# Eight rounds written out with constant waits, 12 slots for exponentials, one fc2 weight buffer and new order tables

## The chip, the core and the metric

The kernel runs on one core of one Trainium2 chip. The metric is device time in microseconds (us) of one execution. Engines are named as in the profile: PE is TensorE's matmuls, PEld its weight loads, DVE VectorE, ACT ScalarE, POOL GpSimd, SP SyncE. Each engine takes its instructions in order; engines meet only through semaphores.

## The reference

One block over 4096 tokens of width 256: layernorm, then causal attention with 16 heads of 16, plus a mixture of 8 experts (top 2, 1280 slots each), and the sum.

```python
xn = layernorm(x)
q, k, v = split_heads(xn @ in_proj_weight.T)          # 16 heads of 16
att = softmax(q @ k.T / 4 + causal_mask)
a = (att @ v) @ out_proj_weight.T
gates, idx = top_k(softmax(xn @ wg), 2)               # normalised gates
disp = dispatch(xn, idx, C=1280)                      # (8, 1280, 256)
h = silu(disp @ fc1_w.T + fc1_b)                      # (8, 1280, 1024)
y = h @ fc2_w + fc2_b
f = layernorm(xn + sum(gates * y[slot])) * gamma + beta
out = x + a + f
```

## The kernel before

A first stage normalises x, computes q, k, v and the routing. Then come eight rounds. A round does two heads (one on rows 0 to 63 of the array, one on rows 64 to 127) and one expert. Each q and k is held as a high and a low part, in 48 rows. A last stage gathers the expert rows, normalises, projects and adds.

The queries are cut into 8 chunks of 512 columns, the keys into 32 tiles of 128. A round is made of steps:

- M: one score tile, query tile by 512 keys, for its row maximum. PE line 964 (with 967 and 969 for the mask), then a reduce on DVE, line 1259. 288 in a round. The Ms of chunks 0 to 3 are done a round ahead (`LEAD = 4`).
- R: the negated maxima of a chunk, transposed on PE (878), copied on DVE (1276) and stored by SP with four small DMAs (537) into two extra rows of q.
- S: one transposed score tile with the maximum already subtracted, PE line 986 (masks 990, 992), then the exponential on ACT (816) into a slot of the tile `prob`. 288 in a round.
- V: four exponentials times v, accumulated in PSUM bank 7, PE line 1016; 72 in a round, each 8 matmul records. The exponentials live in `P_SLOTS = 8` slots, taken in rotation; a V frees four.
- O: the finished chunk copied by ACT (822), transposed on PE (878), divided on DVE (1284 to 1288), stored by SP (544).
- X, H, Y: the expert, in 5 slabs of 256 slots. X transposes gathered rows, H is fc1 (PE 1048) with its silu on ACT (833, 837) and POOL (719, 721), Y is fc2 (PE 1062) with its sum on DVE (1300, 1303).

M, S, H and Y use half of the array's rows each, so that a step on one half can run beside a step on the other. V uses all 128 rows and four groups of 32 columns; R, O and X use the whole array.

The order of the steps on PE is a string of letters, searched ahead of time: `FIRST_ORDER` for round 0, `ORDER` for rounds 1 to 6, `LAST_ORDER` for round 7. A letter takes the next step of its kind; a digit behind it is the head or a change of PSUM bank. F stands for the next of X, H and Y, and G for the activation of H. ACT, DVE, POOL and SP walk through the same list.

Round 0 and round 7 are written out. Rounds 1 to 6 are a hardware loop of three passes of two rounds (line 273). In the loop a semaphore's target isn't known when the program is built, so class `Waits` (line 231) keeps it in a register and adds to it ahead of a wait (`reg_add`, line 254). At a round's end PE waits for its own last O and Y and increments `round_done` (lines 1066 to 1068); SP and POOL wait for that before they begin the next round's loads and the copy of v (line 659).

The fc2 weights (1 MB) have two buffers, `w2_sb[0]` and `w2_sb[1]`, filled a round ahead (line 493) with the round's other loads, two of which go out behind each R and O.

Of the kernel before, what the change touches and what calls it, by code (L numbers as in the profile page):

```python
# [13 lines left out]
P = 128  # L14
# [32 lines left out]
P_SLOTS, GROUP = 8, 4  # L47
# [17 lines left out]
    "M0M1M2M3M4M5M6M0M1R2M3M4M5M6M0M1M2M3M4M5M6S0M1S2M3S4S5M6S1M0M2R3M4M6S5M1M0M2VM3S5M4S6M5M1VM0M6S2M3M4S5S1M0M6M2"  # L65
    "M3M5S4M1M0VM4S6M2S3M5M1S6M0S3VS4S6S2R3M5M1M4M0S3M6M2S5O3VM1M5S4S0M6S2S3M4S0M2M1S5M6M3VS0M4M5S2M1M6S0S3M2VM4S0"
    "M5S3M1S6M0S2M3M4M6M5VS2M1M0S3VM4S2S6M3S5S1R0M2S6M4M5S1M3M0VM6M2S1M4M5VS3S1S0M6M2M4M5S3S1S0M6S3M2O1VS4S0M5M3VM6"
    "S2M4S0S1M5M3S6M2M4S0S5M1M3S6VS2M0M5S4S6M1VM3S2S0M4M5M6S1S3M2M0S4VS1M5M3S6M4VM2M0S1S5S6M3M4S1S2VS5R0S6M1M2M3S4"
    "M5VM0M6S1S4F2M3M1M4M5O0VF63S2S1FM4M5FS2S0FM1S4FM2FS5M0M1S4FS2FM5M0VM4GS1F25M0FM6M1FM4FM0GS6FS1M3FS4M6FFM0GM1M3"
    "M4F6GVM0M1VM2M3F40FS6M1FS2S5M3FM6FS1M2S3FM5FM6FF12M3GM5FFM6M3FM4M5GFS6FFS3FM0FS4M6M5M3VVM0M4S6FFS5S3M0FM6FM4M5"  # L70
    "S0S3FM6FFS0M4M3M5VF60FM1S2FM4M3FM5S2S1FS4FS2M3FM1S5FM4M3F2GO5R1VVM4M3S5F21GFM6FM4FM5M3S6FM0S4FS5S3M6FS4S0FM5M3"
    "M6M4S0GVVF50M3S6FM2S4FS6M3FGS4M2FM6S3FM2FFM6M1S4FS2FS3M6M4FM1M2VVS3S6M4S1FM2FFM3S4S6M2S1FFS3S4VM2S6S1S3S0M5VS4"
    "M6S2M1S5S3VM0S6M4M2S1S5VS3S0M6F14M5FS3M2FM0S6FS5M3VS2S6S0FM5FM3FS2M6M5FM0GM3F2O6R5GVVS0M1M3S6F52FS1FFM4S3M0FS6"
    "S4S0S1VFS3S6S4FM0M1FS3GM6M4VVS0F31M6FGM5S4FM0S6FM5FM2FS0S4M5FM6FM2M0VM5M4FS6M2FFS0M5FM4FM6S2S0FFS5S4FS2M6VS0M5"
    "S4S2S1M3VS6S0M5M4S2M3VS1M6F50S4FM2FS3M1M6S4VM2S3M1M4S6FFS3S2FM6M1S4FFGM3M2M6M4F1VM3M2VM5M6F43GS1FS2FM5S0FM6S1"
    "S2FS5S0FM1M6FS2FGM5M1VS0S2S6S5M4M1VM0S4M1S2O6M5S0M4S1R2VGVS6S0M5S1M4F23FS6FS5M0S1M4VM6S5S0S1FM4FM6M5S0S4S1VVS0"
# [106 lines left out]
LEAD_M = TPC * LEAD * (LEAD + 1)  # L183
# [15 lines left out]
def hidden_at(f, w, h):  # L199
    return 4 * f + 2 * w + h  # L200
# [25 lines left out]
Y_STORES = (SLABS + 1) // 2, SLABS // 2  # L226
CONSTS2 = 5 + 2 + 3 + 1 + E + 6
W_LOADS = 16 * 7


class Waits:

    def __init__(self, engine, sem, per_round, start=0, wait=None, per_pass=None, lead=0):
        self.wait = wait or engine.wait_ge
        self.engine, self.sem, self.at = engine, sem, start
        self.base = start + per_round + lead
        self.per_pass = per_pass or 2 * per_round  # L240
        self.reg = engine.alloc_register(f"{engine.engine.name}_{sem.name}_{start}_{engine.bass.next_id()}")
        engine.reg_mov(self.reg, start)
        self.waited = False
# [7 lines left out]
    def move(self, value):  # L251
        if value != self.at:
            assert value > self.at, (self.sem.name, value, self.at)
            self.engine.reg_add(self.reg, self.reg, value - self.at)
            self.at = value

    def begin_loop(self):
        self.move(self.base)
        self.waited = False

    def end_pass(self):
        self.move(self.base + self.per_pass)
        self.at = self.base
        self.waited = False


def rounds(engine, one, waits):


    one(0, 0, 0, FIRST)  # L270
    for w in waits:
        w.begin_loop()
    with engine.Fori(0, ROUNDS // 2 - 1) as n:
        one(2 * n + 1, n, 1, PLAN)
        one(2 * n + 2, n + 1, 2, PLAN)
        for w in waits:
            w.end_pass()
    one(ROUNDS - 1, ROUNDS // 2 - 1, 1, LAST)


def build(nc, x, wqkv, wo, wg, w1, b1, w2, b2, gamma, beta, out):
    with ExitStack() as ctx:  # L282
# [37 lines left out]
        tanh = sb("tanh", [P, 2, CH])  # L320
# [1045 lines left out]
```

## Time and profile before

| | us |
|---|---|
| median of 3 runs | 2249.14 |
| range of the runs | 2245.2 to 2253.01 |
| the profiled execution's own time | 2246.16 |
| its span, first to last instruction | 2244.4 |
| PE busy in the span | 2068.5 (92%) |
| DVE busy | 1694.1 (75%) |
| ACT busy | 1541.1 (69%) |
| POOL busy | 682.8 (30%) |

The page gives the busy time of each engine, the span in 40 slices, the DMA queues, the chain that ended last, and groups of instructions by line. A group's row shows busy time, the mean of one in ns, and the idle time of its engine just before it with what ended most of it. Matmul ends are modelled, so a busy PE says little on how full it is; the starts are better evidence. PEclk (or a number like 0.80 in a table of windows) is the granted TensorE clock as a share of full speed.

### The profile page before, as it was taken

The numbers are of one execution on the slowest core, as the hardware profiler recorded it, in microseconds if no ns is written. First come the engines' busy times: TensorE is split into PE (matmuls) and PEld (weight loads), VectorE is DVE, ScalarE is ACT, GpSimd is POOL, SyncE is SP. The second block draws the span as 40 slices with busy tenths as digits, with TensorE's granted clock in tenths as the row PEclk, the third lists the DMA queues.
The fourth block names the chain that finished last, engine by engine and source line by source line (L and its number), as shares of the span: only waits on it lengthen the run. The fifth ranks groups of instructions, "written<-read, shape, count | busy, mean of one in ns | idle before, by whom it ended". The sixth has DMA issues, their size and how long they took to land. (4 is left out here: it accounts for less than half of the span.)

```text
span 2244.4 us, 56314 instructions
## 1 busy us (share of the span) xinstructions
PE 2068.5 (92%) x17544; PEld 1260.2 (56%) x17544; DVE 1694.1 (75%) x3186; ACT 1541.1 (69%) x3258; POOL 682.8 (30%) x638
## 2 busy tenths in 40 slices
PE   6938999999999999899999999999999999999537
PEld 4524566566656665565656665566566655666125
DVE  5447987878878887688878887788788887786453
ACT  3403778677787788577878778678877887877501
POOL 3066423133303231142303320323123321323663
PEclk9966999999999999899999999899999999999869
DMA  5794210022112211121102211221112211000544
GB/s 184 260 136 35 52 40 16 13 48 46 31 31 47 46 36 30 24 46 36 49 19 43 45 36 30 44 45 37 31 27 42 41 50 31 20 17 14 156 128 154
DMA packets 104327, 124.47 MB, mean 55 GB/s; under 512 B 44818, under 2 KB 80148, under 8 KB 102500
## 3 DMA queue, kind: packets, MB, share of 16 engines
q1 hardware_dynamic: 94948, 101.56, 20.4%
q0 software_dynamic: 9088, 19.22, 3.4%
q8 instruction: 159, 2.61, 0.6%
q14 instruction: 132, 1.08, 0.2%
HBM read 80.30 MB, written 39.92 MB: 54 GB/s over the span
## 5 line engine op out<-in xcount | busy, mean ns | idle before, releaser
L1259 DVE TENSOR_REDUCE part<-bank 128x1 f32<-128x512 f32 (+3 forms) x2304 | 1359.0, 641 | 343.3 <-PE bank L964 256.8
L816 ACT ACTIVATE zone<-bank 128x512 f32<-128x512 f32 (+3 forms) x2304 | 1154.8, 571 | 447.8 <-PE bank L986 259.4
L964 PE MATMUL bank<-k_op,q_op 48*128 48x512 f32 (+3 forms) x2304 | 844.8, 494 | 24.9 <-DMA k_op<-qk_d 15.6
L986 PE MATMUL bank<-q_op,k_op 50*128 50x512 f32 (+3 forms) x2304 | 821.3, 477 | 33.8 <-DMA q_op<-rows 18.5
L1016 PE MATMUL bank<-zone,v_op 128*17 128x512 f32 (+3 forms) x4608 | 570.9, 569 | 4.0 <-ACT zone L816 3.9
L986 PEld LDWEIGHTS bank<-q_op,k_op 50*128 50x128 f32 x2304 | 356.5, 188 | 274.1 <-issue 143.0
L964 PEld LDWEIGHTS bank<-k_op,q_op 48*128 48x128 f32 x2304 | 361.9, 191 | 216.8 <-issue 90.7
L719 POOL TENSOR_TENSOR tanh<-tanh,zone 128x512 f32<-128x512 f32 x160 | 205.1, 1282 | 889.5 <-ACT tanh L837 889.2
L1048 PE MATMUL bank<-slab_xt,w_sb 64*128 64x256 f32 x2560 | 403.6, 384 | 0.3 <-ACT slab_xt L846 0.3
L1062 PE MATMUL bank<-w_sb,zone 64*128 64x256 f32 x2560 | 393.9, 380 | 0.9 <-POOL zone L721 0.9
L1062 PEld LDWEIGHTS bank<-w_sb,zone 64*128 64x128 f32 x2560 | 287.4, 187 | 29.9 <-issue 6.4
L1048 PEld LDWEIGHTS bank<-slab_xt,w_sb 64*128 64x128 f32 x2560 | 289.7, 188 | 25.9 <-DVE part L1259 1.7
L721 POOL TENSOR_TENSOR zone<-tanh,zone 128x512 f32<-128x512 f32 x160 | 204.2, 1276 | 29.0 <-POOL tanh L719 29.0
L1016 PEld LDWEIGHTS bank<-zone,v_op 128*17 128x17 f32 x4608 | 87.2, 96 | 173.3 <-issue 102.7
L833 ACT ACTIVATE zone<-bank,b1h_sb 128x256 f32<-128x256 f32 x320 | 135.3, 481 | 17.4 <-PE bank L1048 16.1
L837 ACT ACTIVATE tanh<-bank,b1h_sb 128x256 f32<-128x256 f32 x320 | 136.6, 493 | 0.0
L693 POOL DMA_INDIRECT slab_x<-xn_d,slot_cur x82 | 79.9, 974 | 161.9 <-PE bank L878 136.8
L967 PE MATMUL bank<-tab_m,eye 64*128 64x128 bf16 x512 | 98.6, 235 | 0.0
L992 PE MATMUL bank<-tab_s,eye 64*128 64x128 bf16 x512 | 91.7, 222 | 0.0
L864 ACT ACTIVATE zone<-bank 128x512 f32<-128x512 f32 x16 | 8.7, 594 | 118.3 <-PE bank L878 118.3
L990 PE MATMUL bank<-tab_s,eye 64*128 64x64 bf16 x512 | 85.4, 206 | 0.0
L969 PE MATMUL bank<-tab_m,eye 64*128 64x64 bf16 x512 | 82.0, 194 | 0.0
(121 smaller groups left out, 1294.7 us busy)
## 6 DMA issues: line engine op xcount, KB each, us to landing
qk_d<-zone SPq DMA_DIRECT2D x16, 1024.0 KB, 5.4
q_op<-qk_d SPq DMA_DIRECT2D x48, 256.0 KB, 6.1
k_op<-qk_d SPq DMA_DIRECT2D x48, 256.0 KB, 6.2
y_d<-y_sb SPq DMA_DIRECT2D x40, 256.0 KB, 2.1
zone<-in_x SPq DMA_DIRECT2D x16, 512.0 KB, 6.9
w_sb<-in_w SPq DMA_DIRECT2D x32, 256.0 KB
w_sb<-in_w SPq DMA_DIRECT2D x8, 1024.0 KB
xn_d<-zone SPq DMA_DIRECT2D x8, 512.0 KB, 8.6
```

What stands on the lines that cost most here:

```text
L719: g.tensor_tensor(tanh[:, m % 2], tanh[:, m % 2], z, ALU.mult).then_inc(gated, 1)
L721: g.tensor_tensor(z, tanh[:, m % 2], z, ALU.add).then_inc(hid_done, 1)
L816: s.activation(prob[:, k % P_SLOTS, off:], bank[plan.bank[x]][:, 0:CH - off], ACT.Exp).then_inc(s_done, 1)
L833: s.activation(hid[(nth * SLABS + f) % 2][:, c8, :], z[:, v * D:(v + 1) * D], ACT.Identity, bias=b1h_sb[par][:, c8:c8 + 1], scale=0.5)
L837: last = s.activation(tanh[:, m % 2, v * D:(v + 1) * D], z[:, v * D:(v + 1) * D], ACT.Tanh, bias=b1h_sb[par][:, c8:c8 + 1], scale=0.5)
L964: last = t.matmul(o[:, 0:w], q_[own, i * P:(i + 1) * P], km[own, j * CH:j * CH + w], start=True, stop=True)
L967: t.matmul(o[:, w - P:w], eye[both, HALF:], tab_m[both, :], start=False, stop=False, skip_group_check=True)
L986: last = t.matmul(o[:, 0:CH - off], k_[own, b * P:(b + 1) * P], q[own, c * CH + off:(c + 1) * CH], start=True, stop=True)
L1016: last = t.matmul(v_bank[VW * quad:VW * quad + OW, off:], v_op[par][:, b, h, :], prob[:, slot, off:], start=grp == 0 and not (c == 0 and b ...
L1048: last = t.matmul(bank[plan.bank["H", f, w, h]][:, v * D:(v + 1) * D], w1_sb[par][own, d % DC, d // DC, (2 * w + v) * P:(2 * w + v + 1) * ...
L1062: last = t.matmul(bank[plan.bank["Y", f, h]][:, j * D:(j + 1) * D], hid[buf][own, c8, j * P:(j + 1) * P], w2_sb[par][own, c8, :], start=c8 ...
L1259: v.tensor_reduce(part[:, h, i, j:j + 1], bank[plan.bank[x]][:, 0:w], AX.X, ALU.max).then_inc(m_free, 1)
```

## The change

All eight rounds are written out on every engine. The registers, the loop and the end-of-round wait on PE are gone; each wait has a constant, and is left out where an earlier one already reached it. `P_SLOTS` goes from 8 to 12, so that up to 12 exponentials may be waiting for their V. The 8 KB a partition for that come from the second fc2 weight buffer. SP now loads the one buffer at the start of each round, when the previous round's M, S and expert steps are counted complete on PE, and PE's first Y of a round waits for the load. The three order strings are new. POOL's copy of v waits for the V steps of the previous round.

```diff
-P_SLOTS, GROUP = 8, 4
+P_SLOTS, GROUP = 12, 4
 FIRST_ORDER = (
-    "M0M1M2M3M4M5M6M0M1R2M3M4M5M6M0M1M2M3M4M5M6S0M1S2M3S4S5M6S1M0M2R3M4M6S5M1M0M2VM3S5M4S6M5M1VM0M6S2M3M4S5S1M0M6M2"
+    "M0M1M2M3M4M5M6M0M1M2M3M4R5M6M0M1M2M3M4M5M6M0M1M2M3S4M5M6S0M1R4S2M0M3S5M6S2M1M5M4M2S0M3M6M1M0M5VM4M2M3M6S1S0S1"
...
 class Waits:
-    def __init__(self, engine, sem, per_round, start=0, wait=None, per_pass=None, lead=0):
...
-        self.reg = engine.alloc_register(f"{engine.engine.name}_{sem.name}_{start}_{engine.bass.next_id()}")
...
+    def __init__(self, engine, sem, wait=None):
+        self.wait, self.sem, self.at = wait or engine.wait_ge, sem, 0
 
     def reach(self, value):
-        if value > self.at or not self.waited:
-            self.move(max(value, self.at))
-            self.waited = True
-            self.wait(self.sem, self.reg)
...
+        if value > self.at:
             self.at = value
+            self.wait(self.sem, value)
+
+def rounds(one):
+    for r in range(ROUNDS):
+        one(r, FIRST if r == 0 else LAST if r == ROUNDS - 1 else PLAN)
...
-        zone = sb("zone", [P, 16384])
+        zone = sb("zone", [P, 18432])
...
-        w2_sb = [sb(f"w2_sb{i}", [P, HC, D]) for i in range(2)]
+        w2_sb = sb("w2_sb", [P, HC, D])
...
+            def load_w2(r):
+                sp.dma_start(w2_sb[:, :, :], w2[r:r + 1].rearrange("o (c p) f -> p (o c) f", p=P)).then_inc(w2_load, 16)
...
-                sp.wait_ge(round_done, r + 1)
-                if nth > 0:
-                    sp.sem_inc(idle, 1)
-                    sp.wait_ge(f_dve, r * SLABS)
-                sp.sem_inc(idle, 1)
+                if r == 0:
+                    load_w2(0)
+                if r > 0:
+                    sp.wait_ge(m_ready, r * N_M)
+                    sp.wait_ge(s_ready, r * N_S)
+                    sp.wait_ge(f_ready, r * N_F)
+                    load_w2(r)
+                    sp.wait_ge(f_dve, r * SLABS)
...
             def v_operand(r, par):
-                wait(round_done, r)
+                if r > 1:
+                    wait(pv_done, P_SLOTS // GROUP + (r - 1) * N_V)
...
-            def pe_round(r, half, nth, plan):
-                par = nth % 2
-                pe.wait_ge(qk_load[par], 192 * (half + 1))
+            def pe_round(r, plan):
+                half, par = divmod(r, 2)
+                if r == 0:
+                    pe.wait_ge(qk_load[0], 192)
...
                         if step == 0:
+                            if f == 0:
+                                pe.wait_ge(w2_load, 16 * (r + 1))
...
-                pe.wait_ge(o_used, 2 + r * NC + NC)
-                pe.wait_ge(f_ready, r * N_F + N_F)
-                pe.sem_inc(round_done, 1)
```

PE's stream where round 2 ends and round 3 begins, before (`negb` is R, `o_sb` is O, `v_op` is V; `x2` means two alike in a row):

```order
L1016 MATMUL bank<-zone,v_op 17x128 x2
L254 REGISTER_ALU
L878 MATMUL bank<-ident,negb 16x128 [waits negb_done]
L254 REGISTER_ALU
L878 MATMUL bank<-ident,negb 16x128 [waits negb_done]
L254 REGISTER_ALU
L878 MATMUL bank<-ident,o_sb 128x128 [waits o_ready]
L878 MATMUL bank<-ident,o_sb 128x128 x3
L1066 ISA
L1067 ISA [waits o_used]
L254 ISA [waits f_ready]
L273 COMPARE_AND_BRANCH
```

The same place after the change (`slab_x` is X, the first step of the next round):

```order
L991 MATMUL bank<-zone,v_op 17x128 x2
L852 MATMUL bank<-ident,negb 16x128 [waits negb_done]
L852 MATMUL bank<-ident,o_sb 128x128 [waits m_free,o_ready]
L852 MATMUL bank<-ident,o_sb 128x128 x3
L852 MATMUL bank<-ident,negb 16x128 [waits negb_done]
L852 MATMUL bank<-ident,slab_x 128x128 [waits m_free,slab_dma]
L852 MATMUL bank<-ident,slab_x 128x128 x3
```

The register additions, the two waits for PE's own results and the branch are gone, and the X of the next slab stands right behind the last O and R.

PE's stream at the fifth and sixth V of chunk 5 in a round of `ORDER`, before:

```order
L1016 MATMUL bank<-zone,v_op 17x512 x4
L254 REGISTER_ALU
L986 MATMUL bank<-q_op_51,k_op_52 128x512 [waits m_free]
L254 REGISTER_ALU
L964 MATMUL bank<-k_op_52,q_op_51 128x512 [waits s_done]
L254 REGISTER_ALU
L986 MATMUL bank<-q_op_51,k_op_52 128x512 [waits s_done]
L254 REGISTER_ALU
L964 MATMUL bank<-k_op_52,q_op_51 128x512 [waits s_done]
L254 REGISTER_ALU
L986 MATMUL bank<-q_op_51,k_op_52 128x512 [waits f_dve]
```

After:

```order
L939 MATMUL bank<-k_op_50,q_op_49 128x512 [waits m_free]
L991 MATMUL bank<-zone,v_op 17x512 x8
L961 MATMUL bank<-q_op_49,k_op_50 128x512 [waits m_free]
L961 MATMUL bank<-q_op_49,k_op_50 128x512 [waits s_done]
L939 MATMUL bank<-k_op_50,q_op_49 128x512 [waits s_done]
```

The two V stand together (x8 in place of x4) where six M and S stood between them. Over a round of `ORDER` the 72 V stand in 63 runs before and 53 after; runs of V, R, O and X together number 67 before and 60 after. In `FIRST_ORDER` it is 75 and 69, in `LAST_ORDER` 63 and 59. The four exponentials of a V are issued by PE, on the mean, 2.9 S ahead of what the V needs before and 4.7 S after. In `LAST_ORDER` neighbouring M and S on opposite halves of the array form 212 pairs and 72 singles before, 189 pairs and 118 singles after; in `ORDER` 238 and 100 before, 236 and 104 after.

SP's stream at the same end of a round, after:

```order
L510 DMA q_op_51<-rows 1x4x128 [waits row_free]
L510 DMA q_op_51<-rows 1x4x128 x3
L517 DMA ao_d<-ao_sb 128x4x32 [waits row_free]
L465 DMA w_sb<-in_w 128x8x256 [waits f_ready,s_ready,m_ready]
L517 DMA ao_d<-ao_sb 128x4x32 [waits f_dve,row_free]
L445 DMA q_op_49<-qk_d 16x4096 x2
```

Line 465 is the 1 MB load of fc2 weights. It stands behind the last eight small row DMAs of the old round; ahead of the change it was among the loads that line 478 spreads over the round. The first Y of a round is step 121 of 849 in the new `ORDER` and was step 126 in the old.

## Rows read from the trace of the kernel before

**Rows 1.** The page's first part: busy us, share of the span, instructions.

```profile
PE 2068.5 (92%) x17544; PEld 1260.2 (56%) x17544; DVE 1694.1 (75%) x3186; ACT 1541.1 (69%) x3258; POOL 682.8 (30%) x638
```

**Rows 2.** Windows by round, rounds 1 to 7: busy, granted clock, DMA share, GB/s.

```profile
core 0: us, PE busy (x) PEld busy (x) DVE busy (x) ACT busy (x) POOL busy (x), PEclk, DMA share, GB/s
442.90:684.40 241.50, 238.12 (x2112) 143.81 (x2112) 195.39 (x358) 186.72 (x391) 61.68 (x53) 0.98 0.19 38
684.40:925.20 240.80, 232.68 (x2114) 141.83 (x2114) 195.48 (x356) 186.19 (x391) 63.03 (x54) 1.00 0.19 38
...
1650.10:1886.20 236.10, 232.87 (x2114) 141.96 (x2115) 194.99 (x357) 186.23 (x391) 61.97 (x53) 1.00 0.19 38
1886.20:2106.00 219.80, 217.25 (x1960) 130.31 (x1959) 151.69 (x271) 181.85 (x391) 76.45 (x68) 1.00 0.14 40
```

**Rows 3.** Waits in round 6, 1650.1 to 1881.5: in total, times, longest.

```profile
PEld bank L986 <- issue: 13.9, 17, 0.9
PEld bank L1016 <- issue: 13.2, 44, 0.4
...
PEld bank L986 <- DVE part L1259: 10.2, 12, 0.9
PEld bank L964 <- DVE part L1259: 9.4, 12, 1.6
...
PEld bank L1016 <- ACT zone L816: 4.4, 12, 0.7
```

**Rows 4.** Line 273, the loop's own instructions: duration min/median/max in ns.

```profile
L273 PEldq COMPARE_BRANCH  x3: 83/3986/5202, 919.6 to 1885.1; - x3
L273 DVEq COMPARE_BRANCH  x3: 55/56/63, 920.1 to 1885.8; - x3
```

**Rows 5.** Timeline of PE, first matmul of rounds 3, 5 and 6: start, us, idle before.

```profile
925.16 0.80 PE L986 MATMUL bank<-q_op,k_op 50*128 50x512 f32 x2 [6.13 <-issue]
...
1409.62 0.80 PE L986 MATMUL bank<-q_op,k_op 50*128 50x512 f32 x2 [4.75 <-issue]
...
1650.14 0.60 PE L986 MATMUL bank<-q_op,k_op 50*128 50x512 f32 x2 [0.47 <-DMA q_op<-rows]
```

**Rows 6.** PE in the first 25 us of rounds 1 to 6: busy (matmuls), clock, DMA.

```profile
442.90:467.90 25.00, 24.19 (x194) 0.80 0.17 39
684.40:709.40 25.00, 24.97 (x244) 1.00 0.24 40
925.20:950.20 25.00, 25.00 (x187) 0.70 0.09 20
1167.40:1192.40 25.00, 24.99 (x222) 0.86 0.22 40
1409.60:1434.60 25.00, 24.98 (x201) 0.77 0.17 34
1650.10:1675.10 25.00, 24.95 (x244) 1.00 0.23 39
```

**Rows 7.** Timeline of PE around one V, and around two V in a row.

```profile
801.22 0.59 PE L986 MATMUL bank<-q_op,k_op 50*128 50x512 f32 x2
801.74 1.05 PE L1016 MATMUL bank<-zone,v_op 128*17 128x512 f32 x8
802.72 0.49 PE L986 MATMUL bank<-q_op,k_op 50*128 50x512 f32 x2
...
838.10 0.47 PE L964 MATMUL bank<-k_op,q_op 48*128 48x512 f32 x2
838.50 1.91 PE L1016 MATMUL bank<-zone,v_op 128*17 128x512 f32 x16
840.34 0.50 PE L964 MATMUL bank<-k_op,q_op 48*128 48x512 f32 x2
```

**Rows 8.** Line 254, register additions in round 6: duration min/median/max in ns.

```profile
L254 PEldq ALU_OP  x653: 32/32/36, 1650.2 to 1886.0; - x164
```

**Rows 9.** SP's timeline where round 6 begins, and the first Y of round 6.

```profile
1648.85 5.04 SPq L537 DMA_DIRECT2D q_op<-rows  x8
1654.24 0.39 SPq L544 DMA_DIRECT2D ao_d<-ao_sb  x1
...
L1062 PE MATMUL bank<-w_sb,zone x320: 373/376/480, 1684.1 to 1875.2; 64*128 64x256 f32 x160
```

**Rows 10.** DMA issues of 1 MB: engine, count, KB each, us from issue to landing.

```profile
qk_d<-zone SPq DMA_DIRECT2D x16, 1024.0 KB, 5.4
```

**Rows 11.** The longest stall of round 0, in the waits of 166 to 440 us.

```profile
PE bank L986 <- DMA q_op<-rows: 16.7, 2, 13.3
```

**Rows 12.** The page's group of DVE's reduces: busy us, mean ns, idle before.

```profile
L1259 DVE TENSOR_REDUCE part<-bank 128x1 f32<-128x512 f32 (+3 forms) x2304 | 1359.0, 641 | 343.3 <-PE bank L964 256.8
```

More of the change, by code:

```diff
@@ L110 @@
+    "S0S2S3VS1S6S4VS5S0S2S3S1VS6S4S5S0S2VS3VS1S6S4S5S0VO2S3S1S6S4S5S0VS2S3S1S6VS4S5S0S2VS3S1VS6S4S5VS0S2S3VVO1"
 )
@@ L223, in free_at @@
     return "D", nth * SLABS + x[1] + 1
-Y_STORES = (SLABS + 1) // 2, SLABS // 2
 CONSTS2 = 5 + 2 + 3 + 1 + E + 6
-W_LOADS = 16 * 7
+W_LOADS = 16 * 6
 class Waits:
-    def __init__(self, engine, sem, per_round, start=0, wait=None, per_pass=None, lead=0):
[L237 to L240, printed above, removed]
-        self.reg = engine.alloc_register(f"{engine.engine.name}_{sem.name}_{start}_{engine.bass.next_id()}")
-        engine.reg_mov(self.reg, start)
-        self.waited = False
-    def reach(self, value):
-        if value > self.at or not self.waited:
-            self.move(max(value, self.at))
-            self.waited = True
-            self.wait(self.sem, self.reg)
[L251 to L254, printed above, removed]
-            self.at = value
[L257 to L278, printed above, removed]
+    def __init__(self, engine, sem, wait=None):
+        self.wait, self.sem, self.at = wait or engine.wait_ge, sem, 0
+    def reach(self, value):
+        if value > self.at:
+            self.at = value
+            self.wait(self.sem, value)
+def rounds(one):
+    for r in range(ROUNDS):
+        one(r, FIRST if r == 0 else LAST if r == ROUNDS - 1 else PLAN)
 def build(nc, x, wqkv, wo, wg, w1, b1, w2, b2, gamma, beta, out):
@@ L358, in build @@
         prob = view(8192, P_SLOTS * CH).rearrange("p (s t) -> p s t", s=P_SLOTS)
-        hid = [view(12288 + i * 2048, 2048).rearrange("p (c t) -> p c t", c=HC) for i in range(2)]
+        hid = [view(14336 + i * 2048, 2048).rearrange("p (c t) -> p c t", c=HC) for i in range(2)]
         x_in = [view(i * 1024, 1024).rearrange("p (j d) -> p j d", j=TPC) for i in range(2)]
@@ L492, in loads @@
                         out.append(load(w1_sb[par][HALF * h:HALF * h + HALF, :, o], src[h ^ o, h], w_load[par]))
-                out.append(load(w2_sb[par][:, :, :], w2[bass.ds(r, 1)].rearrange("o (c p) f -> p (o c) f", p=P), w_load[par]))
                 out.append(load(b1_sb[par][:, :], b1[:, bass.ds(r, 1), :].rearrange("p o c -> p (o c)"), w_load[par]))
@@ L850, in _ @@
             act.sem_inc(o_ready, 1)
-            scores = Waits(act, s_ready, N_S)
-            slots = Waits(act, pv_done, N_V)
-            sums = Waits(act, pv_done, N_V, P_SLOTS // GROUP)
-            o_bufs = Waits(act, o_used, NC)
-            hidden = Waits(act, f_ready, N_F)
-            tanhs = Waits(act, hid_done, N_H)
-            rounds(act, act_round, (scores, slots, sums, o_bufs, hidden, tanhs))
+            scores = Waits(act, s_ready)
+            slots = Waits(act, pv_done)
+            sums = Waits(act, pv_done)
+            o_bufs = Waits(act, o_used)
+            hidden = Waits(act, f_ready)
+            tanhs = Waits(act, hid_done)
+            rounds(act_round)
             def act_back(i, par):
@@ L929, in _, with take_bank, free_after @@
             pe.wait_ge(rt_dve, 18)
[L931 removed]
+            def take_bank(key, plan, r):
                 before, b = plan.before[key], plan.bank[key]
                 if before is not None:
[L935 removed]
+                    kind, count = free_at(before, r, plan)
                     by_kind[kind].reach(count)
[L937 to L938 removed]
+                elif r > 0:
+                    for kind, count in free_after(b, r):
                         by_kind[kind].reach(count)
                 return bank[b]
[L942 to L944 removed]
+            def free_after(b, r):
+                counts = [free_at(p.user[b], r - 1, p) for p in ((FIRST if r == 1 else PLAN),) if b in p.user]
                 return {kind: max(c for k, c in counts if k == kind) for kind, _ in counts}.items()
[L947 to L949 removed]
+            def pe_round(r, plan):
+                half, par = divmod(r, 2)
+                if r == 0:
+                    pe.wait_ge(qk_load[0], 192)
                 q, k_ = q_op[par], k_op[par]
```

266 lines of the change are left out of this document (129 added, 137 removed).

## The prediction

> **What bounds the kernel now.** I read four views in this order. First the page's busy shares [rows 1]: PE 92%, DVE 75%, ACT 69%. No engine is plainly full, so the next view is the table of windows by round [rows 2]. The reader is to see that a round of the loop has the same work each time (2112 to 2114 matmuls, DVE 194 to 195 us, ACT 186 us) and yet takes between 236.1 and 241.5 us. So some 36 to 46 us of DVE's and 50 of ACT's time is idle in each round, while PE is busy from end to end. Third, the waits inside round 6, the undisturbed one [rows 3]: PE's weight loads wait 10.2 + 9.4 = 19.6 us for DVE's reduces, 4.4 us ahead of a V for an exponential, and over 27 us "for issue", which stands where PE goes over to or from a V and has nothing visible to wait for. PE sets the pace of a round, with DVE close behind. Round 7 has less for DVE (151.7 us) and is the same in kind: PE 217 of 219.8 us.
>
> Fourth, what differs between the rounds. Two things do, and both sit at the seams. One is the loop's branch: on PE it took 3986 and 5202 ns in the two passes that went back, and 83 ns in the third, which fell through; on DVE it never took over 63 ns [rows 4]. PE stood idle for 6.13 and 4.75 us in front of rounds 3 and 5, against 0.47 in front of round 6 [rows 5]. The other is the clock: in the first 25 us of rounds 2 and 6 the granted clock is 1.00 and 244 matmuls start; in rounds 1, 3, 4 and 5 it is 0.80, 0.70, 0.86 and 0.77, that is, part of the stretch at 1.2 GHz in place of 2.4, and 194, 187, 222 and 201 start [rows 6]. Ahead of each of these PE had drained for some microseconds at the end of a round.
>
> The Trainium skill, in "Runtime: NRT & Kernel Launch", section "Instruction fetch mechanics", says that instructions are prefetched in sequence and that a taken branch to a page outside the window stalls the engine for the fetch. By that rule a straight program has no such stall at all, and the trace agrees as far as it goes: two branches taken cost 4 and 5 us on PE, the one not taken cost nothing [rows 4].
>
> **The change part by part.** The sum is made against the profiled execution's own 2246.16 us; the median of the runs is 2249.14, 3 us more, and the final figure is moved by that.
>
> 1. The branch. 6.13 - 0.47 = 5.7 and 4.75 - 0.47 = 4.3 us of idle PE go [rows 5], all of it on the path, since ACT and DVE had nothing either: -10.0 us. The work that is late next is the first S, whose row DMAs had landed.
>
> 2. The end-of-round wait. In front of round 6 PE is idle for 0.47 us after waiting for its own O to finish [rows 5], at each of the seven seams about the same or a little more. Now the X of the next slab stands behind O and R, and needs only a free bank and rows gathered long before. The O itself still waits for ACT's copy and the last V, so the drain at the seam shrinks but stays. 7 x 0.5 = -3.5 us.
>
> 3. The clock. At 244 matmuls in 25 us, 9.8 a us, the missing 50, 57, 22 and 43 cost 5.1, 5.8, 2.3 and 4.4 us, 17.6 in all [rows 6]. The two behind the branches (5.8 + 4.4 = 10.2) I count as gone, since rounds 2 and 6 begin without the long gap and keep the full clock. The other two (7.4) followed a seam as short as those of rounds 2 and 6, so a short seam has it about half the time; the seam gets shorter still, and I take half: -3.7. Together -13.9 us, bounds 0 and -17.6.
>
> 4. The order of V. From the start of a V to the next matmul is 802.72 - 801.74 = 0.98 us, and for two in a row 840.34 - 838.50 = 1.84 [rows 7]: leaving the V once less saves 2 x 0.98 - 1.84 = 0.12. Before a V, 0.40 and 0.52 us pass from the start of the matmuls ahead of it [rows 7], where at 9.8 matmuls a us [rows 6] two take 0.2: going over costs 0.2 to 0.3. A run less saves some 0.35 us. `ORDER` has 7 runs fewer over V, R, O and X (67 to 60): 2.5 us a round, times 6 = 15; where DVE is the one that is late next the gain is lost, and I take four fifths: -12 us. Bounds: -5 (the 0.12 alone) and -21 (all 10 runs of V fewer count). `FIRST_ORDER` and `LAST_ORDER` have 6 and 4 runs fewer: -3.5. But `LAST_ORDER` has 23 more turns of M and S that stand alone (189 + 118 against 212 + 72), each up to 0.2 us: up to +4.8, half of it counted since ACT is late in that round's second half: +2.4. Part 4 in sum: -13.
>
> The Trainium skill, in "TensorEngine Tiling (Array Packing)", section "Key Properties", says that a change of tiling mode drains TensorE. That gives a sign to part 4, and the trace agrees: a V has 0.2 to 0.3 us in front of it that no wait explains, and the second of two in a row has none [rows 7].
>
> 5. Twelve slots. The exponentials that a V needs are 4.7 S ahead in place of 2.9. PE's waits for ACT in front of a V are 4.4 us a round [rows 3]; the most that can go is that, and of the 19.6 us for DVE's banks another order may free or add any part. I take -1.5 us a round, x 6 = -9. Bounds: 0 and -24 from ACT; with a quarter of DVE's waits either way (5 us a round) the ends are +30 and -54.
>
> 6. Registers. PE carried out 653 additions of 32 ns in round 6, 20.9 us of its sequencer's time [rows 8]. PE's array was nearly always busy meanwhile, so they lie beside it, except just behind a stall. I count nothing, and keep -20 us over the whole as the other end. The same additions on DVE and ACT lie beside their instructions.
>
> 7. The fc2 load. It is issued behind the eight row DMAs of the old round, which in front of round 6 ran from 1648.85 to 1653.9, with one issue at 1654.24 [rows 9]: so at about 4 us into the round. A 1 MB transfer of this kernel took 5.4 us from issue to landing [rows 10]; with the next loads mixed in I bound it by 5 and 15 us. It lands 10 to 19 us into the round. The first Y of round 6 came at 1684.1, 34 us in [rows 9], and is at step 121 in place of 126, so 15 us or more are left: cost 0. Its cover is the X and H work of the first slab; without that cover, each microsecond late would cost PE one, seven times. What stands behind the load in SP's queue is one store and the loads of a round ahead; the rows of chunks 2 and 3 have gone before it. In round 0 the row DMAs already wait behind the weight loads (13.3 us, [rows 11]) and will do so again, since the same bytes are ahead of them: 0.
>
> Sum: -10.0 - 3.5 - 13.9 - 13 - 9 = -49.4 us. That makes 2196.8 for the profiled execution and 2249.1 - 49.4 = 2199.7 for the median. I forecast 2200 us.
>
> **The rivals.** (a) Only the seams gain. The old order was also searched, the waits for DVE's banks may fill what the V leave, and then parts 4 and 5 are 0: -27.4 us, 2222 us. For it speaks that DVE has 195 of 236 us busy; against, that its 41 us of idle time end on PE [rows 2].
>
> (b) More than I count: the register additions delayed PE behind every stall (-20), the rest of the clock's loss goes too (-3.7), and waits shrink by 2 us more a round (-12): -85, 2164 us.
>
> (c) The clock falls at all seven seams, since all of them still drain PE: 7 x 5.1 = 36 in place of 17.6 us, 18 more than now. With -13.5 from parts 1 and 2 and half of parts 4 and 5 (-11) that is -6.5 us, 2243 us, no change.
>
> (d) Slower: the new `ORDER` makes PE wait for DVE. Place: the M and S that take a bank from a reduce, 19.6 us a round now [rows 3]. The V that stand together keep PE for 1.84 or more us in which it feeds neither DVE nor ACT; DVE needs some 0.64 us for a reduce [rows 12] and then runs dry, and catches up late in the round. The seams give 27.4 us over seven; the sum turns to a loss once these waits grow by over 27.4 / 6 = 4.6 us a round beyond what the runs save. At 8 us a round it is +48 - 27 = +21, 2270 us. For it: pairs in a row go from 9 to 15, and two runs of three V appear. Against: DVE has 41 us of slack a round to catch up in.
>
> (e) The change doesn't do what it says: the straight program has fetch stalls of its own. Round 0 is written out already, and its longest stalls on PE have a DMA as their releaser, not "issue" [rows 11], so this has little weight.
>
> **How the numbers follow.** Forecast case 0.60; (a) 0.17; (b) 0.10; (c) 0.05; (d) 0.07; (e) 0.01. The likeliest case's own range is 2180 to 2216. The range reaches to (b) below and past (a) above, and stops short of (c) and (d): 2165 to 2234. A difference of about 0.3%, 7 us, is what a measurement can tell from none. Faster by more: the first three cases and a fifth of (c), 0.89; within it: 0.04; slower: 0.07.
>
> **What would show it.** Right on part 1: no idle PE of over 1.5 us at any seam and no branch in PE's rows between 170 and 2100 us. Part 3: the first 25 us of rounds 1 to 6 at 1.00 with 240 or more matmuls in at least four of the six. Part 4: rounds of `ORDER` at 231 to 233 us from first S to first S, against 236.0 undisturbed; if they take 235 or more, (a) holds, if over 238 with PE's waits for DVE over 25 us, (d). Part 5: PE's waits ahead of V for ACT under 3 us a round. Part 6 wrong: a round under 229 us with the waits otherwise the same. Part 7 wrong: PE waits for a DMA at the first Y (line 1039) in any round. The forecast as a whole is wrong above 2222 or below 2175.

## The result, and the profile after

| | before | after |
|---|---|---|
| median of 15 runs, us | 2250.67 | 2230.95 |
| range, us | 2243.46 to 2259.51 | 2221.15 to 2243.02 |
| span of the profiled execution, us | 2244.4 | 2219.4 |

The ratio is 0.9913, with a 95% interval of 0.9892 to 0.9934: faster by 0.9%, some 20 us. The sum said 49 us. The direction and the range hold, the size does not, and by the prediction's own sign (wrong above 2222 us) the forecast as a whole is wrong. The experiments look for the 29 us between.

First the windows of PE in the first 25 us of rounds 1 to 6, to be read beside [rows 6]: us, PE busy (matmuls), granted clock, DMA share, GB/s.

```profile
436.90:461.90 25.00, 24.73 (x243) 1.00 0.36 81
673.20:698.20 25.00, 24.68 (x244) 1.00 0.36 81
911.90:936.90 25.00, 24.67 (x242) 1.00 0.36 81
1149.90:1174.90 25.00, 24.69 (x229) 0.93 0.34 80
1389.10:1414.10 25.00, 24.68 (x229) 0.93 0.36 81
1628.50:1653.50 25.00, 24.69 (x246) 1.00 0.35 81
```

Four of six have the full clock, where there were two, and the two falls that are left there are short (0.93 against 0.70 to 0.86). No branch is left on PE in the rounds and no gap of 5 or 6 us at a seam. So the seams did what they should. Now the windows by round, 1 to 7, beside [rows 2]; the columns are those of [rows 2].

```profile
436.90:673.20 236.30, 231.67 (x2113) 143.09 (x2112) 192.32 (x357) 187.25 (x392) 62.59 (x54) 1.00 0.19 38
673.20:911.90 238.70, 232.96 (x2112) 144.55 (x2112) 191.68 (x354) 187.20 (x392) 62.35 (x54) 0.99 0.19 37
...
1149.90:1389.10 239.20, 234.50 (x2112) 146.45 (x2112) 191.84 (x354) 187.17 (x392) 62.52 (x54) 0.99 0.19 37
1389.10:1628.50 239.40, 234.58 (x2114) 145.64 (x2114) 191.66 (x354) 187.37 (x392) 62.39 (x54) 0.99 0.19 37
1628.50:1863.30 234.80, 230.67 (x2110) 143.41 (x2110) 190.12 (x351) 186.38 (x391) 60.95 (x52) 1.00 0.19 38
1863.30:2082.00 218.70, 217.62 (x1961) 133.17 (x1960) 151.01 (x275) 184.60 (x391) 78.29 (x69) 1.00 0.15 44
```

The rounds of `ORDER` take 234.8 to 239.4 us, where I had written 231 to 233. Something inside the round takes what the order gives. PE's timeline in round 2 shows it (start, us, engine and line, idle before and what ended it):

```profile
738.05 0.22 PE L967 MATMUL bank<-tab_s,eye 64*128 64x128 bf16 x1
742.35 0.62 PE L961 MATMUL bank<-q_op,k_op 50*128 50x512 f32 x1 [4.02 <-DMA q_op<-rows]
742.36 1.04 PE L1023 MATMUL bank<-slab_xt,w_sb 64*128 64x256 f32 x3
742.83 0.98 PE L961 MATMUL bank<-q_op,k_op 50*128 50x512 f32 x1
```

The first S of chunk 4 waits 4.02 us for chunk 4's maxima to land in the extra rows of q. Behind the gap a matmul of the same form lasts 0.98 us, where one at 734.81 lasted 0.58: the granted clock is at 1.2 GHz from 742.6 us on, for 3.4 us. The wait is there in each of rounds 1 to 6, 2.94 to 4.02 us, 19.3 us together, and in no round of the kernel before. SP's timeline just ahead of it:

```profile
732.19 0.38 SPq L517 DMA_DIRECT2D ao_d<-ao_sb  x1
732.62 0.96 SPq L445 DMA_DIRECT2D q_op<-qk_d  x2
733.62 2.44 SPq L510 DMA_DIRECT2D q_op<-rows  x4
736.11 0.96 SPq L445 DMA_DIRECT2D k_op<-qk_d  x2
```

SP stores O of chunk 2, sends the two loads that go out behind every O (256 KB each, for the next round's q), and then chunk 4's four row DMAs of 2 KB. They are issued by 736.06, and PE can go on only at 742.35. In the new `ORDER`, R of chunk 4 stands right behind O of chunk 2 and 24 steps ahead of the S that needs it. In the old order it stood 151 steps ahead, and nobody waited.

### The profile page after: what moved, and what is told of

The parts are those of the page before. It is cut to its first block and busy times, and to the rows that moved or that the text cites. A ratio compares the mean times of both kernels' runs of the same rounds, so it can differ in the third digit from the quotient of the medians.

```text
span 2219.4 us, 44610 instructions
## 1 busy us (share of the span) xinstructions
PE 2051.5 (92%) x17544; PEld 1274.5 (57%) x17544; DVE 1673.5 (75%) x3186; ACT 1546.5 (70%) x3258; POOL 685.9 (31%) x638
## 5 line engine op out<-in xcount | busy, mean ns | idle before, releaser
L961 PE MATMUL bank<-q_op,k_op 50*128 50x512 f32 (+3 forms) x2304 | 845.9, 482 | 35.3 <-DMA q_op<-rows 32.1
L939 PE MATMUL bank<-k_op,q_op 48*128 48x512 f32 (+3 forms) x2304 | 833.4, 491 | 20.0 <-DMA k_op<-qk_d 16.0
L991 PE MATMUL bank<-zone,v_op 128*17 128x512 f32 (+3 forms) x4608 | 553.9, 565 | 0.0
L961 PEld LDWEIGHTS bank<-q_op,k_op 50*128 50x128 f32 x2304 | 366.6, 188 | 212.7 <-issue 63.6
L1023 PE MATMUL bank<-slab_xt,w_sb 64*128 64x256 f32 x2560 | 416.8, 390 | 1.4 <-DVE part L1232 1.2
L1039 PE MATMUL bank<-w_sb,zone 64*128 64x256 f32 x2560 | 400.9, 381 | 0.5 <-POOL zone L695 0.5
L1039 PEld LDWEIGHTS bank<-w_sb,zone 64*128 64x128 f32 x2560 | 297.2, 187 | 24.2 <-issue 1.4
L991 PEld LDWEIGHTS bank<-zone,v_op 128*17 128x17 f32 x4608 | 98.7, 96 | 201.6 <-issue 168.7
L633 POOL COPY v_op<-keep 128x1024 f32<-128x1024 f32 x8 | 8.6, 1072 | 296.8 <-PE bank L991 296.7
```

Source lines behind the costliest of these rows:

```text
L939: last = t.matmul(o[:, 0:w], q_[own, i * P:(i + 1) * P], km[own, j * CH:j * CH + w], start=True, stop=True)
L961: last = t.matmul(o[:, 0:CH - off], k_[own, b * P:(b + 1) * P], q[own, c * CH + off:(c + 1) * CH], start=True, stop=True)
L991: last = t.matmul(v_bank[VW * quad:VW * quad + OW, off:], v_op[par][:, b, h, :], prob[:, slot, off:], start=grp == 0 and not (c == 0 and b ...
L1023: last = t.matmul(bank[plan.bank["H", f, w, h]][:, v * D:(v + 1) * D], w1_sb[par][own, d % DC, d // DC, (2 * w + v) * P:(2 * w + v + 1) * ...
L1039: last = t.matmul(bank[plan.bank["Y", f, h]][:, j * D:(j + 1) * D], hid[buf][own, c8, j * P:(j + 1) * P], w2_sb[own, c8, :], start=c8 == 0 ...
```

## The experiments

All ratios are to the kernel before, run on the same chip beside the experiment. The runs are spread over several chips, so a distance between two medians can differ from that between their ratios by some 5 us; both are given where it matters. The changed kernel was run once more (e9), which gives a second footing for the distances.

| | what | median us | ratio | 95% interval |
|---|---|---|---|---|
| changed | | 2230.95 | 0.9913 | 0.9892 to 0.9934 |
| e9 | the changed kernel again | 2233.74 | 0.9911 | 0.9886 to 0.9935 |
| e1 | old orders | 2215.63 | 0.9822 | 0.9793 to 0.9852 |
| e2 | loads held behind the row DMAs | 2202.4 | 0.9760 | 0.9732 to 0.9788 |
| e4 | R of chunk 4 early | 2200.94 | 0.9758 | 0.9727 to 0.9788 |
| e6 | four loads ahead of the row DMAs | 2256.91 | 0.9979 | 0.9958 to 0.9999 |
| e3 | register additions back | 2237.14 | 0.9926 | 0.9897 to 0.9955 |
| e11 | old orders, register additions | 2218.93 | 0.9841 | 0.9818 to 0.9864 |
| e7 | e2 and the end-of-round wait | 2201.48 | 0.9738 | 0.9712 to 0.9765 |
| e5 | e4 and the seam's M later | 2204.52 | 0.9746 | 0.9720 to 0.9771 |
| e8 | e5 and round 0's weights late | 2201.92 | 0.9733 | 0.9707 to 0.9759 |
| e10 | e2 and a gap at each seam | 2293.41 | 1.0167 | 1.0135 to 1.0199 |

**e1: the old orders in the new frame.** The three strings of the kernel before; all else is as after.

> The changed kernel with the three order strings of the kernel before; rounds written out, constants, 12 slots and one fc2 buffer stay. Theory: the new order gains some 4 us a round on PE but puts S of chunk 4 only 24 steps behind its row transposition R, behind 512 KB of loads in SP's queue, and PE waits 3 to 4 us there in six rounds (19 us) with a short fall of the clock behind each. Then this kernel has no such stall, loses the gain of the order, keeps the two branches' 10 us and most of the clock's 17 us: 2220 to 2228 us, rounds of 236 us. Rival: the writing out itself brings little, and the order brought the 20 us: then 2240 us or more, near the kernel before.

Measured 0.9822, 2215.6 us: clearly below the changed kernel, and below the 2220 to 2228 expected. The new orders, as they stand, cost 15 us by the medians and 20 by the ratios, and all of the gain, twice over, comes from the frame: 1 - 0.9822 is 40 us. There is no wait for rows in rounds 1 to 6. The windows of PE by round (us, busy, clock, DMA):

```profile
446.70:686.60 239.90, 237.90 (x2113) 0.98 0.19 38
686.60:921.30 234.70, 233.33 (x2115) 1.00 0.19 38
921.30:1156.00 234.70, 233.30 (x2115) 1.00 0.19 38
...
1625.30:1859.90 234.60, 233.22 (x2113) 1.00 0.19 38
```

Five of six rounds take 234.6 to 234.7 us with the full clock. The best round of the kernel before took 236.0 [rows 2]. I took that for 1.4 us in each round, which neither a branch nor the clock explains, and e11 and e7 look for it. The traces place it at the seams. From its first S to its last, round 6 takes 231.3 us before and 231.5 in e1, so nothing is gained inside a round. Behind round 6 the kernel before leaves its loop. Its PE there, and then that of e1 at the same place (the last O of round 6 and the first M of round 7):

```profile
1884.07 0.66 PE L878 MATMUL bank<-ident,o_sb 128*128 128x128 f32 x4 [0.44 <-ACT o_sb L822]
1885.95 0.46 PE L964 MATMUL bank<-k_op,q_op 48*128 48x512 f32 x1 [1.23 <-DVE ao_sb L1288]
```

```profile
1859.34 0.66 PE L851 MATMUL bank<-ident,o_sb 128*128 128x128 f32 x4 [0.36 <-ACT o_sb L795]
1859.93 0.50 PE L938 MATMUL bank<-k_op,q_op 48*128 48x512 f32 x1
```

That is 1.88 us against 0.59. At the seams ahead of rounds 2, 4 and 6, where no branch was taken, the next S came 1.12 to 1.30 us behind the start of the last O, against 0.59 in e1: 0.5 to 0.7 us a seam.

**e2: the two loads behind the row DMAs.** The order on PE stays, R of chunk 4 still 24 steps ahead of its S.

```diff
-                    if x[0] in "RO":
+                    if x[0] in "RO" and x != ("O", 2):
                         for load in due[:LOADS]:
```

> The changed kernel, only SP changed: the two q and k loads (512 KB) that went out behind O of chunk 2, directly ahead of the row DMAs of chunk 4, go out behind those. Theory (the row DMAs queue behind the loads): PE's stall of 3 to 4 us at the first S of chunk 4 falls below 1 us in six rounds, 15 us or more are gained, 2205 to 2215 us beside 2231. Rival (R is too late in the order, and four row DMAs need that long whatever stands ahead of them): the stall stays at 2.5 us or more and the time at 2231.

Measured 2202.4 us, 0.9760: 29 us below the changed kernel by the medians and 34 by the ratios, more than expected, and below e1, so now the new orders gain. SP's timeline at the same place in round 2:

```profile
737.74 0.38 SPq L517 DMA_DIRECT2D ao_d<-ao_sb  x1
738.17 2.45 SPq L510 DMA_DIRECT2D q_op<-rows  x4
740.66 0.90 SPq L445 DMA_DIRECT2D q_op<-qk_d  x2
```

No wait for rows of over 0.6 us is left in rounds 1 to 6. The windows of PE by round (us, busy, clock, DMA):

```profile
444.10:677.10 233.00, 231.35 (x2113) 1.00 0.19 38
677.10:911.60 234.50, 232.71 (x2114) 0.99 0.19 38
...
1613.40:1844.90 231.50, 230.36 (x2109) 1.00 0.20 39
```

The loads ahead in the queue made the wait, and the late R is what made it felt. Of the 29 us, 19.3 are the six waits. The rest is the clock: in the changed kernel it fell for 3.4 us at four of the six waits (at 742.6, 981.5, 1220.4 and 1459.4), and from the 80th to the 120th S, just past the wait, round 2 takes 36.8 us where round 6, without a fall, takes 35.2: 1.6 us each, 6.4 in all. That makes 25.7, and rounds 1 to 6 of the two traces differ by 25.6 us (1426.4 and 1400.8). What is left, 3 us by the medians and 8 by the ratios, isn't settled; the intervals reach 5 to 6 us to either side.

**e4: R of chunk 4 early.** One token of `ORDER` moved from behind O of chunk 2 to behind the V pair at step 144.

> The changed kernel with one step of ORDER moved: R of chunk 4 stands behind the V pair at step 144 in place of behind O at step 216, in PSUM bank 0. SP's loads move with it. Both theories of the stall expect it gone: six times 3 to 4 us and the short fall of the clock behind it, 2205 to 2213 us. If the time stays at 2231, the stall had a cover and the missing gain is elsewhere (the seams, or an order that is slower on the chip than its count of runs says).

Measured 2200.9 us, 0.9758, the same as e2, and below the 2205 to 2213 expected. Changing either end of the wait removes it: what stands ahead in the queue, or how early R comes.

**e6: four loads ahead of the row DMAs.**

```diff
-                    if x[0] in "RO":
-                        for load in due[:LOADS]:
+                    if x[0] in "RO" and x != ("R", 4, 0):
+                        n = 2 * LOADS if x == ("O", 2) else LOADS
+                        for load in due[:n]:
                             load()
```

> The changed kernel with four q and k loads (1 MB) ahead of chunk 4's row DMAs in SP's queue in place of two (512 KB). Theory (the row DMAs wait for the loads ahead of them): if none costs 0 and two cost 3 to 4 us of PE, four cost 6 to 8 us at the first S of chunk 4, six times: 2250 to 2258 us. Rival (a fixed latency of row DMAs that late): 3 to 4 us and 2231 us as with two.

Measured 0.9979, 2256.9 us, as the queue theory had it (15 us above the changed kernel by the ratios, 26 by the medians). The first S of chunk 4 in round 2:

```profile
762.39 0.79 PE L962 MATMUL bank<-q_op,k_op 50*128 50x512 f32 x1 [6.38 <-DMA q_op<-rows]
762.40 1.22 PE L1024 MATMUL bank<-slab_xt,w_sb 64*128 64x256 f32 x3
```

The six waits are 5.82 to 6.57 us. No load ahead: none; 512 KB: 2.9 to 4.0; 1 MB: 5.8 to 6.6. The two further loads add 3 us, and 0.9 us of that are their issue by SP. With a fixed latency of the row DMAs the second step would have been no more than that issue time.

**e3 and e11: the register additions.** Both put them back on every engine, e3 in the changed kernel and e11 in e1:

```diff
         if value > self.at:
+            self.engine.reg_add(self.reg, self.reg, value - self.at)
             self.at = value
-            self.wait(self.sem, value)
+            self.wait(self.sem, self.reg)
```

> The changed kernel with the register additions put back on every engine: each wait has its target in a register that is added to just ahead of it, everything else is as in the changed kernel. My count of nothing for them: 2231 us, within 5 us. The other end that I kept: the additions delay PE behind its stalls, 2240 to 2250 us.

> e1 (old orders, written out) with the register additions put back. Rounds 2 to 6 took 234.7 us in e1 and the undisturbed rounds of the kernel before 236.0: theory, the 1.3 us are the register additions, so rounds of 236 us here and e1's 2216 us plus 6 to 10. Rival: they are the end-of-round wait, whose removal was free with the new order but not with the old; then rounds of 234.7 to 235 us and a time within 3 us of e1's.

e3 is 0.9926 against 0.9913 and 0.9911, e11 is 0.9841 against 0.9822. Each is 3 to 4 us dearer by the ratios, with intervals that overlap. In the traces e11's rounds 2 to 5 take 234.5 to 234.7 us, as e1's do, and from a round's last S to the next first S it is 3.20 us against 3.12, and in e3 4.8 against the changed kernel's 4.5. So the additions cost nothing that shows inside a round and 0.1 to 0.3 us at a seam, and the theory I had written for e11 falls: its case is the rival's. What is left for the 0.5 to 0.7 us at a seam is the end-of-round wait with the loop's own instructions. No run parts these two.

**e7: the end-of-round wait back, on top of e2.**

```diff
+                if plan is not LAST:
+                    pe.wait_ge(o_used, 2 + r * NC + NC)
+                    pe.wait_ge(f_ready, r * N_F + N_F)
```

> e2 (loads held) with PE's end-of-round wait put back: at the end of each round but the last PE waits for its own last O and expert step, as in the kernel before. By my part 2 that costs 0.5 us at each of seven seams, 3.5 us: 2206 beside 2202. Rival: the seam is set by ACT's copy and DVE's copy of the last R, which take at least as long, so nothing changes, 2202; or the longer drain lets the clock fall at more seams, 2208 or more.

Measured 0.9738, no dearer than e2's 0.9760. From a round's last S to the next first S both take 4.53 us. With the new order the wait is free, since something else holds the seam as long. PE's timeline of the changed kernel where round 2 begins shows what:

```profile
669.02 1.47 PE L991 MATMUL bank<-zone,v_op 128*17 128x512 f32 x16
670.42 0.28 PE L852 MATMUL bank<-ident,negb 128*16 128x128 f32 x1
671.23 0.65 PE L852 MATMUL bank<-ident,o_sb 128*128 128x128 f32 x4 [0.53 <-ACT o_sb L796]
671.92 0.28 PE L852 MATMUL bank<-ident,negb 128*16 128x128 f32 x1
672.04 0.61 PE L852 MATMUL bank<-ident,slab_x 128*128 128x128 f32 x4
673.21 0.50 PE L939 MATMUL bank<-k_op,q_op 48*128 48x512 f32 x1 [0.56 <-DVE rows L1249]
```

X follows O and R at once, but the M behind it takes bank 6 from the last R and waits 0.56 us for DVE to copy that. Before, the seam had 0.47 us of idle time [rows 5]; it has about the same now, at another place.

**e5: that M two steps later, on top of e4** (`F5M6S3S0` becomes `F5S3S0M6`).

> e4 (R of chunk 4 early) with one more step of ORDER moved: the M in bank 6 that opens a round, and waits 0.56 us for DVE's copy of the last R, stands behind the first two S. Theory: PE's 0.56 us of idle time in front of it goes at six seams, 3 us, and the short fall of the clock at a seam gets rarer, up to 3 us: 2195 to 2199 beside 2201 us. Rival: what stands behind it waits for the same drain, since O and R still end the round: no change, 2201.

Measured 0.9746 against e4's 0.9758: no change that can be told, the rival's case. The idle time in front of the M is gone from the list of PE's gaps, and from last S to first S the seam falls from 4.5 to 3.9 us, but the rest of the round grows from 228.6 to 229.2: the rounds keep their 233 us.

**e8: round 0's weights late, on top of e5.**

```diff
                 if r == 0:
-                    load_w2(0)
+                    due = loads(0, 0)[12:] + [lambda: load_w2(0)] + due
...
-            for load in loads(0, 0):
+            for load in loads(0, 0)[:12]:
                 load()
```

> e5 with round 0's expert weights (1 MB fc1, the biases, 1 MB fc2) loaded behind the first row DMAs, two at an R or O, in place of ahead of them. Theory: round 0's row DMAs wait behind 2 MB as chunk 4's wait behind 512 KB; PE's idle 10.4 and 2.1 us at the first S of chunks 0 and 1 go, 8 to 13 us gained over e5: 2185 to 2192 us. Rival: the row DMAs are slow there for another reason (the scatter of POOL, the 3 MB of q and k before them), and the idle time stays: as e5.

Measured 0.9733, e5 0.9746: 3 us by the ratios, inside the intervals, where 8 to 13 were expected. PE's waits from 140 to 230 us, first e5's and then e8's:

```profile
PE bank L939 <- DMA k_op<-qk_d: 16.5, 1, 16.5
PE bank L961 <- DMA q_op<-rows: 15.8, 2, 13.6
```

```profile
PE bank L939 <- DMA k_op<-qk_d: 22.3, 1, 22.3
PE bank L961 <- DMA q_op<-rows: 8.8, 3, 5.0
```

The wait for rows falls from 15.8 to 8.8 us, and the wait for k, which comes first, grows from 16.5 to 22.3. Most of the idle time has moved forward, and the two waits together only go from 32.3 to 31.1 us. Why the load of k landed later with less behind it isn't settled.

**e10: a gap at each seam, on top of e2.** PE waits at the start of rounds 1 to 7 for the fc2 weights.

```diff
                 if r == 0:
                     pe.wait_ge(qk_load[0], 192)
+                else:
+                    pe.wait_ge(w2_load, 16 * (r + 1))
```

> e2 (loads held) with PE made to wait at the start of rounds 1 to 7 until the round's fc2 weights have landed, so that each seam has a gap of some 8 to 10 us in place of 1. Theory: a gap costs its length and a fall of the clock of 7 to 17 us behind it, of which 0.4 us are lost for each us: 7 times 9 plus 4 to 7, that is 90 to 110 us over e2's 2202. The start of the gap and its end also tell when the load lands: 9 to 11 us after the round's first step, far ahead of the first Y at 34 us. Rival: the clock's fall in the kernel before belonged to the loop and not to the gap; then the gap alone, 60 to 70 us, and a clock of 1.00 behind each seam.

Measured 1.0167, 4.1% or 92 us above e2. PE's timeline where round 4 begins:

```profile
1189.13 1.11 PE L852 MATMUL bank<-ident,slab_x 128*128 128x128 f32 x4 [10.65 <-DMA w_sb<-in_w]
```

And the 34 us from there in two windows of PE (us, busy and matmuls, clock, DMA):

```profile
1189.10:1206.10 17.00, 16.97 (x142) 0.78 0.06 16
1206.10:1223.10 17.00, 17.00 (x160) 1.00 0.54 86
```

Rounds take 246.0 to 247.0 us, 13 to 14 more than e2's 233. Of these 10.7 are the gap and the other 2 to 3.5 the clock, which is still at half speed for 7.6 us after PE begins again. So a gap is enough to bring the fall of the clock, without a loop, as the theory had it, but the fall costs 2 to 3.5 us a gap here where I had expected 4 to 7. The gap also dates the load: it had landed by 1189, some 10 us into the round.

## Why the prediction was right or wrong, by its steps

- **The step that failed.** The sum had no term for PE's waits on the row DMAs: part 7 followed one load through SP's queue and took everything else on it as harmless, and parts 4 and 5 compared the orders on PE alone. The runs showed six waits of 2.9 to 4.0 us there, 19.3 us, with 6.4 us of the clock behind them, and 29 to 34 us gained when they go (e2, e4). The bullet on part 7 has the detail.
- **What bounds the kernel.** Right. PE sets the round, and a wait of PE is paid in full: e2, e6 and e10 show three sizes of gap that come back in the time. One reading was off: [rows 2] give DVE 41 to 46 us of idle time a round, not 36 to 46; no term rests on it.
- **Part 1, the branch.** Right in kind: no branch and no gap of over 1.5 us is left at any seam. It wasn't measured alone; with part 2 in them, the seams ahead of rounds 3 and 5, from last S to first S, went from 9.4 and 8.0 us to 3.1 in e1.
- **Part 2, the end-of-round wait, -3.5 us.** Right in size with the old orders: 0.5 to 0.7 us at a seam, and 1.5 where the loop is left. Parts 1 and 2 together can be read from the traces: from a round's last S to the next first S, the six seams ahead of rounds 2 to 7 take 33.7 us before and 18.8 in e1. That is 14.9 us where the two parts had 13.5 over seven. With the new orders removing the wait brings nothing (e7), since the 0.56 us before the first M took its place.
- **Part 3, the clock, -13.9 us.** Undersized. In e1 the parts 1 to 3 together came to 40 us by the ratio, where I had 27.4. From first S to last, rounds 1, 3, 4 and 5 of the kernel before took 237.6, 238.3, 234.2 and 236.8 us, and rounds 2 and 6, with the full clock throughout, 231.3: the falls had cost 21.7 us in the profiled execution, and not the 17.6 that the first 25 us show. e1 lost 5 us in this way in round 1 and none later. Seams and rounds 1 to 6 together make 30 us between the two traces; round 0 and the last stage took 7 us more in e1's, so that the spans differ by 22.6. The other 10 of the 40 aren't measured by part. A likely place is the clock: the profiled execution had a mean granted clock of 0.957, the eleven of the kernel before beside e1 0.947 to 0.955, and those of e1 0.959 to 0.963, so the one profile that I read had fewer falls than most. No trace of such an execution is there to show it.
- **Parts 4 and 5, the order and the twelve slots, -13 and -9 us.** Right in direction and oversized. Without a fall of the clock, rounds 1 to 5 take 233 us in e2 against 234.6 in e1, and round 6, behind which `LAST_ORDER` begins, 231.5. That is 1.7 us a round and once 3.1, where parts 4 and 5 had 2.0 and 1.5 a round; over the whole e2 is 13 us below e1 where they had 22. How it divides between runs of V and slots isn't measured, as no run has the new orders with 8 slots. With the old orders the twelve slots gave nothing inside a round (231.5 us in e1, 231.3 before). My sign for (a), rounds of 235 us or more, was met in five of six rounds, and misled: the rounds were long by the waits for rows. Rival (d) is refuted: PE's weight loads waited less for DVE's reduces in round 6, 7.5 + 5.7 = 13.2 us against 19.6 [rows 3]. Those of V waited 2.0 us for ACT against 4.4, as part 5 had it, while those of M waited 8.1 us for ACT. The waits in round 6 of the changed kernel (in total, times, longest):

```profile
PEld bank L939 <- ACT zone L790: 8.1, 10, 0.9
...
PEld bank L939 <- DVE part L1232: 7.5, 11, 0.9
PEld bank L961 <- DVE part L1232: 5.7, 9, 0.9
...
PEld bank L991 <- ACT zone L790: 2.0, 5, 0.5
```

- **Part 6, registers, 0.** Right within what e3 and e11 can tell: 3 to 4 us by the ratios with intervals that overlap, 0.1 to 0.3 us at a seam, none inside e11's rounds.
- **Part 7, the fc2 load, 0.** Right for that load: no round waits for it, and e10 has it landed some 10 us in, 24 ahead of the first Y. But this is where the sum failed. It followed one DMA through SP's queue and stopped. The new order also moved R of chunk 4, and each R issues four DMAs whose landing PE waits for. I had compared the orders by what stands on PE and never by the steps from each R to its S (24 in place of 151), nor by what goes out on SP just ahead of it. That one wait, 3.2 us in each of six rounds with the clock's share behind it, is 25.7 us of the 29 that were missing, and taking it away (e2) gives 2202 us, beside the 2200 forecast.
- **The rivals.** (a) gave 2222 us and came nearest, for a wrong reason: it had the order bring nothing, while the order brings 13 us and loses 29 (by the medians). None of the rivals was a row DMA. That the forecast of 2200 and e2's 2202 agree is partly luck, as the frame was undersized by 13 us and the order oversized by 9.

The fastest versions are e2, e4, e5, e7 and e8, at ratios of 0.973 to 0.976 that the intervals don't tell apart. e2 changes one condition of the changed kernel and beats it by 1.5% and the kernel before by 2.4%.

## What to carry to other kernels

When an order of steps is searched anew, compare the two orders on every queue and not only on the engine that bounds: for each step that issues a DMA, count how far ahead of its user it stands and what was sent on the same queue just before. Large loads that are hung on convenient events can come to stand ahead of a small transfer that someone waits for; hold them behind it. And a short stall of TensorE can be dearer than its length, as a fall of the clock may come on top: here 1.6 us behind four of six stalls of 3 to 4 us.

## What the runs showed of the hardware

- Four DMAs of 2 KB, issued behind 512 KB and behind 1 MB of loads on the same queue, were waited for 2.9 to 4.0 us and 5.8 to 6.6 us, and not at all with none of these loads ahead (e2). The four were the same each time; what had been issued ahead of them set the wait.
- The price of the half clock was smaller than its length in each case: 1.6 us for a fall of 3.4 us, and 2 to 3.5 us for the last 7.6 us of a fall of 17.1 us, whose first part lay in a gap of 10.7 us. In the kernel before, falls of 10.2, 17.1, 6.8 and 13.7 us made rounds 1, 3, 4 and 5 longer by 6.3, 7.0, 2.9 and 5.5 us.
- The clock can fall behind a gap of 3 us, and the length of the gap alone doesn't decide it. In the changed kernel it fell behind four of the six waits (2.99 to 4.02 us) and not behind the other two (2.94 and 3.00 us); in e9, the same kernel, it fell in or behind five (2.72 to 3.43 us) and not behind one of 3.08.
